# Second attention: the transposes that turn the row maxima, one per group in place of four

## The diff under test

For one group the maxima of all four query tiles lie side by side, (two parts) x (four heads) x (four tiles) = 32 columns, and one transpose turns them into 32 rows of 128. Before, four transposes turned 8 columns each into 8 rows of 512. ScalarE's copy is 32 x 128 in place of 8 x 512, each DMA reads 16 rows of 128 in place of 4 rows of 512 for the same four rows of `qa`, and VectorE reads `negmax` with heads ahead of tiles.

```diff
-        negmax_parts = sb("negmax_parts", [P, NT, 2 * H])
-        negmax_rows = sb("negmax_rows", [2 * GH, 2, T], F32R)
+        negmax_parts = sb("negmax_parts", [P, GROUPS, 2, GH * NT])
+        negmax_rows = sb("negmax_rows", [2 * GH * NT, 2, P], F32R)
...
                         sp.dma_start(qa[ROW_MAX + low::SLOT, g, :].bitcast(F32),
-                                     negmax_rows[GH * low:GH * (low + 1), g % 2, :].bitcast(F32)
+                                     negmax_rows[GH * NT * low:GH * NT * (low + 1), g % 2, :].bitcast(F32)
                                      ).then_inc(s["max_rows_in"], 16)
...
-                    copy(negmax_rows[:, n % 2], proj_ps[0][0:2 * GH, :]).then_inc(s["wgt_rows_ok"], 1)
+                    copy(negmax_rows[:, n % 2], proj_ps[0][0:2 * GH * NT, 0:P]).then_inc(s["wgt_rows_ok"], 1)
...
-                            parts = negmax_parts[:, :, 2 * GH * g:2 * GH * (g + 1)].rearrange("p t (two h) -> p t two h", two=2)
+                            parts = negmax_parts[:, g].rearrange("p two (h t) -> p two h t", t=NT)
+                            maxima = negmax[:, :, heads].rearrange("p t h -> p h t")
                             dve.wait_ge(s["unit_max"], level("unit_max", 2, b, GROUP_UNITS * (g + 1)))
-                            v.tensor_copy(parts[:, :, 0].bitcast(F32R), negmax[:, :, heads]).then_inc(s["wgt_step"], 1)
+                            v.tensor_copy(parts[:, 0].bitcast(F32R), maxima).then_inc(s["wgt_step"], 1)
                             dve.wait_ge(s["wgt_step"], level("wgt_step", 2, b, 2 * g + 1))
-                            v.tensor_tensor(parts[:, :, 1].bitcast(F32R), negmax[:, :, heads], parts[:, :, 0],
+                            v.tensor_tensor(parts[:, 1].bitcast(F32R), maxima, parts[:, 0],
                                             ALU.subtract).then_inc(s["wgt_step"], 1)
...
                     pe.wait_ge(s["wgt_step"], level("wgt_step", 2, b, 2 * (n + 1)))
-                    for t in range(NT):
-                        ins = nc.tensor.transpose(proj_ps[0][0:2 * GH, P * t:P * (t + 1)],
-                                                  negmax_parts[:, t, 2 * GH * n:2 * GH * (n + 1)], ident[:])
-                    ins.then_inc(s["wgt_turned"], 1)
+                    nc.tensor.transpose(proj_ps[0][0:2 * GH * NT, 0:P], negmax_parts[:, n].rearrange("p two k -> p (two k)"),
+                                        ident[:]).then_inc(s["wgt_turned"], 1)
```

## The computation

```python
qkv: (x @ W + b).reshape(B, T, 16, 8).transpose(0, 2, 1, 3)      # 16 heads of 8 channels
attn = einsum('bhqd,bhkd->bhqk', q, k) / sqrt(8)
attn = attn - slopes[None, :, None, None] * (T - 1 - arange(T))   # by the key's position
attn = where(tril, attn, finfo.min)
p = softmax(attn, axis=-1)
out = einsum('bhqk,bhkd->bqhd', p, v).reshape(B, T, 128) @ Wo + bo
```

## Where the time went without the edit

| what | value |
|---|---|
| median of 3 runs | 1655.65 us (1653.09 to 1657.77) |
| the profiled execution | 1643.52 us, span 1641.7 us |
| PE busy | 1459.5 us (89%) |
| DVE busy | 1038.8 us (63%) |
| ACT busy | 856.7 us (52%) |
| POOL busy | 562.6 us (34%) |
| mean granted TensorE clock, whole span | 0.885 |
| from 690 to 1180 us of the span | PE busy 61 to 64 of each 70 us, granted clock 0.68 to 0.78 |

### Profiler output for the unedited kernel

How to read it: one execution, slowest core, us unless ns; L and a number is a source line. 1 busy time by engine, 2 the same in 40 slices (tenths; PEclk the granted TensorE clock), 3 DMA queues, 4 the chain that set the end, 5 groups by cost and what they waited for, 6 DMA issues and landing times.

```text
span 1641.7 us, 32507 instructions
## 1 busy us (share of the span) xinstructions
PE 1459.5 (89%) x11178; PEld 871.2 (53%) x11178; DVE 1038.8 (63%) x2269; ACT 856.7 (52%) x1995; POOL 562.6 (34%) x737
## 2 busy tenths in 40 slices
PE   5889999999999868688999999998986999999997
PEld 3444444444444336355555555555545777777775
DVE  4766867668676649646556565565525677667665
ACT  4666666566666522145445454444544545555553
POOL 2655656556565514000000000000001555555555
PEclk9999999999999969559768787787877999999999
DMA  7100000000000000000000000000001000000000
GB/s 143 25 1 1 1 0 0 0 0 0 0 0 1 1 20 1 1 2 4 2 3 3 3 3 3 3 3 3 3 2 50 1 8 6 2 5 6 6 7 13
DMA packets 40258, 13.77 MB, mean 8 GB/s; under 512 B 23440, under 2 KB 39836, under 8 KB 40148
## 3 DMA queue, kind: packets, MB, share of 16 engines
q1 hardware_dynamic: 40148, 12.27, 3.3%
HBM read 9.64 MB, written 2.10 MB: 7 GB/s over the span
## 4 chain that ended last, share of the span: by engine, by line
PE 50%; issue 17%; DVE 16%; POOL 9%; ACT 4%; SPq 1%; DMA 1%; POOLq 0%; ACTq 0%; DVEq 0%
POOL act_lo L687 7%; PE proj_ps L1482 6%; PE proj_ps L1285 6%; PE unit_ps L1379 5%; PE unit_ps L1525 4%; PE proj_ps L1327 4%; PE proj_ps L1287 3%; PE proj_ps L1286 3%; PE unit_ps L1521 3%; DVE negmax L1051 2%; ACT probs L749 2%; DVE negmax L1166 2%; DVE delta L966 2%; PE score_ps L1525 2%; DVE qa L1130 1%
## 5 line engine op out<-in xcount | busy, mean ns | idle before, releaser
L629 POOL TENSOR_TENSOR on_diag<-probs,ident 128x256 f32<-128x256 f32 x256 | 186.7, 729 | 208.0 <-ACT probs L749 205.7
L749 ACT ACTIVATE probs<-unit_ps,negmax 128x128 f32<-128x128 f32 (+3 forms) x352 | 183.7, 533 | 77.0 <-DVE negmax L1051 75.9
L1166 DVE TENSOR_REDUCE negmax<-unit_ps 128x2 f32<-128x768 f32 (+3 forms) x160 | 132.3, 847 | 135.2 <-PE unit_ps L1525 135.2
L687 POOL TENSOR_TENSOR act_lo<-act_s,act_hi 128x512 fp32r<-128x512 f32 x128 | 164.1, 1289 | 144.7 <-ACT act_hi L884 144.5
L851 ACT ACTIVATE pt<-unit_ps 128x256 f32<-128x256 f32 (+1 forms) x192 | 114.4, 632 | 132.4 <-PE unit_ps L1525 129.9
L1051 DVE TENSOR_REDUCE negmax<-unit_ps 128x2 f32<-128x256 f32 (+3 forms) x176 | 141.8, 818 | 55.7 <-PE unit_ps L1379 50.5
L1379 PE MATMUL unit_ps<-k_all,q_all 64*128 64x128 f32 (+3 forms) x704 | 147.5, 497 | 0.0
L1238 DVE TENSOR_TENSOR act_f<-silu,unit_ps 128x512 f32<-128x512 f32 x144 | 97.5, 685 | 76.3 <-ACT silu L900 72.1
L1521 PE MATMUL unit_ps<-sub_bf 32*128 32x96 bf16 (+3 forms) x2816 | 114.7, 218 | 34.7 <-DVE qa L1130 26.3
L612 POOL TENSOR_TENSOR prstd<-pvar,power 128x4 f32<-128x4 f32 x32 | 32.3, 1009 | 329.3 <-DVE pvar L934 328.6
L900 ACT ACTIVATE silu<-unit_ps 128x512 f32<-128x512 f32 x144 | 85.2, 597 | 110.9 <-PE unit_ps L1287 104.4
(11 more groups left out here) (231 smaller groups left out, 3325.1 us busy)
## 6 DMA issues: line engine op xcount, KB each, us to landing
x<-in_L_attn_x SPq DMA_DIRECT2D x8, 256.0 KB, 4.6
out<-x SPq DMA_DIRECT2D x8, 256.0 KB, 2.3
qa<-negmax_rows SPq DMA_DIRECT2D x64, 8.0 KB
w_raw<-in_L_attn_P_q SPq DMA_DIRECT2D x1, 512.0 KB, 5.4
w_raw<-in_L_attn_P_k SPq DMA_DIRECT2D x1, 512.0 KB, 7.3
w_raw<-in_L_attn_P_v SPq DMA_DIRECT2D x1, 512.0 KB, 7.6
po_raw<-in_L_attn_P_o SPq DMA_DIRECT2D x1, 512.0 KB, 4.4
e_raw<-in_L_ffn_Wg SPq DMA_DIRECT2D x4, 128.0 KB, 2.3
```

The lines of the kernel that those rows point to most:

```text
L629: nc.gpsimd.tensor_tensor(on_diag[:, u % 2], probs[:, u % NU, :, P * t:P * (t + 1)], ident[:].unsqueeze(1).broadcast_to([P, 2, P]), ALU.mu ...
L687: nc.gpsimd.tensor_tensor(act_lo[:, n % NA, i], (act_s if n else act_f)[:, i], act_hi[:, n % NA, i].bitcast(F32), ALU.subtract).then_inc(s ...
L749: nc.scalar.activation(probs[:, u % NU, i, 0:w], score_units[u % NU][:, i, 0:w], ACT.Exp, bias=negmax[:, t, 2 * c + i:2 * c + i + 1], accu ...
L1166: v.tensor_reduce(negmax[:, t, GH * g + 2 * pair:GH * g + 2 * pair + 2], fill_ps(2 * (SLOTS * g + u))[:, :, at:at + P * (t + 1)], AX_X, AL ...
```

## On the chip

Change in run time: +1.0%.

| | before | changed |
|---|---|---|
| median | 1654.17 us (1645.03 to 1657.77, 6 runs) | 1669.14 us (1663.21 to 1675.75, 6 runs) |
| ratio | | 1.0101, 95% interval 1.0066 to 1.0136 |
| profiled span | 1641.7 us | 1674.0 us |
| granted clock, whole span | 0.885 | 0.848 |

What follows compares the result with a forecast made beforehand. TensorE was taken to bound the kernel where the change acts. Savings of 7.0 us (shorter copy, 24 groups) and 4 us (transposes, 8 last groups), together 11 us, gave 1644.5 us, 8 times in 10 between 1636 and 1653.

Steps and rivals of the forecast that it cites:

- the removed time is in a stage at a granted clock of about 0.78; I expect the clock to stay there: In the second attention's stage, TensorE's granted clock was expected to stay at about 0.78; no time was given for it.
- the saved transposes count little where ScalarE is busy: In three groups of four ScalarE first copies the values' result, so ending the transposes earlier doesn't move its maxima copy.
- the shorter copy is what reaches the projection: ScalarE's copy of the maxima shortens by 0.29 us, and only this reaches the projection in 24 groups: 7.0 us.
- the last group of each batch saves 0.5 us: No values' copy is ahead there and TensorE goes on to other work, so saved transposes count: 8 x 0.5 = 4 us.
- the sum of 11 us: Total predicted saving: 7.0 us from the shorter copy in 24 groups plus 4 us from the batches' last groups.
- the DMAs of 16 short rows cost nothing: DMAs before the next group's scores: landing 0.5 us beyond the slack in 32 groups would cost 16 us; held unlikely.
- the chain behind moves along and keeps its waits: After the maxima copy, the projection, its copy and qa move along with it and keep their waits; no separate size.

## Afterwards

### Why the prediction was wrong

It forecast 1644.5 us, between 1636 and 1653, with 0.77 for faster; measured were 1669.14 us against 1654.17 us, 1.0% slower.

**The main cause** is TensorE's clock. In the traces, from the first to the last transpose of the maxima, the changed kernel had a mean granted clock of 0.66 where the kernel before had 0.77, so about 375 us in place of 238 us at 1.2 GHz. That stretch grew from 517.8 to 551.5 us, 33.7 us, while what comes before and after it kept its length. These two executions lie further apart than the medians. By the clocks of all executions, the changed kernel typically spent 487 us of its whole span at the lower level and the kernel before 412 us, and at about 0.36 us lost for each such us that is 27 us, less 11 us won by shorter groups: an estimate of 16 us, where 15.0 us were measured.

**What lets the clock fall** are TensorE's waits of about 1 us, most of them for qa, the operand of the scores that VectorE finishes once in a group. With seven transposes that nobody reads put into these waits and ahead of two other steps near the end of each batch, the clock in the stretch was 0.93 in the changed kernel and 0.95 in the kernel before, it fell 5 times in either in place of 20 and 16 times, and they took 1559.80 and 1571.67 us. The filling is also more work. Three transposes for nothing at another place of the group, away from the waits, left 22 falls; but seven of them away from the waits were not tried.

**The step that failed** is "the removed time is in a stage at a granted clock of about 0.78; I expect the clock to stay there". It was put as an aside, with no price. The profile before already showed the stage switching between the levels. What the clock costs there, the changed kernel shows: a group takes 17.2 us with four fifths of it at the lower level against 12.3 us at the full clock, so one such group eats the saving of 14 groups. A term of that size belonged in the range, and its sign was open.

**That the saved transposes count little where ScalarE is busy** with the values' copy, and that the shorter copy is what reaches the projection, 0.29 us in each of 24 groups: right in mechanism and nearly in size. The copy went from 0.57 to 0.25 us, and such groups at the full clock from 12.66 to 12.32 us. **That the last group of each batch saves 0.5 us**, as no such copy is ahead there, was too much: with the waits filled, it went from 19.07 to 18.76 us, 0.31 us. The two misses nearly cancel, so the sum of 11 us is in part luck. With the waits filled in both, and the same median clock (0.941 and 0.942), the kernels differ by 11.9 us in their medians; with 4 runs each and ranges that overlap this is support, not proof of the number.

**That the DMAs of 16 short rows cost nothing:** right. TensorE's matmuls waited for them once, 0.7 us.

**That the chain behind moves along and keeps its waits:** true of the waits' length (0.93 us for qa, 0.96 us before), and just this is the trap. The waits kept their length but came at other moments.

**Why shorter groups run at the lower clock for longer** is shown only in part, and the cause stays open. In the traces the clock falls somewhat more often and, the larger part of it, stays down longer: 17.4 us on average at each of 20 falls, for 12.4 us at each of 16 before. It isn't that a denser TensorE is throttled more: in the two kernels with the waits filled TensorE is busy for 95% and 94% of the stretch, for 92% in the changed one, and their clock is the highest. It isn't only that the three transposes were work that held the clock: with none put back, but an idle wait of up to 0.5 us in their place in 22 groups, the kernel took 1653.31 us, 16 us less than the changed one, and the clock stayed down for 13.8 us on average. Nor is it shown to be only the length of the groups. The three transposes put back beside the one, with the short copy kept, gave 1631.45 us and 10.4 us at a fall; put at another place in the group, 1641.01 us and 9.8 us, although the groups at the full clock were in five of six cases no longer than in the changed kernel (12.78 and 12.77 us). The long copy alone put back gave 1663.78 us, not clear of the changed kernel's scatter. So idle time alone helped, and work helped more; whether by its amount or by its moment, no run tells. A rule that would have given the 0.66 ahead of the run was not found. The Trainium skill, page "TensorE: Matmul & The Clock Gate", section "What's actually happening", says that the clock follows how busy TensorE has been lately, and that the stretches over which this is judged run free of the kernel. By that rule, the same kernel should scatter, and it does: ten executions of the kernel with the idle wait ranged from 1627.26 to 1660.73 us, with clocks from 0.896 to 0.869.

### What to carry to other kernels

Where the granted clock of a stage is a mix of the two levels, its mean is no constant: before counting saved time there, look in narrow windows at what comes just ahead of each fall, and give the clock a term and a range of its own. Here waits of 1 us on TensorE that recur in every group cost far more than their length: those over 0.3 us sum to 41 to 46 us in the stage, and filling most of them won 84 and 109 us. So first close such waits, or put work that must be done anyway into them, and then shorten the rest: the change that lost 15 us here won 12 us by the medians once the waits were filled. And compare such kernels over several executions; a single profile of each differed by twice the medians' difference. With the clock of each execution at hand, the time at the lower level can be priced and taken out of the comparison.

### What was not expected of the hardware

- Seven transposes for nothing in each of 40 places made either kernel 5 to 7% faster: from 1669.14 to 1559.80 us and from 1655.34 to 1571.67 us. TensorE's own busy time went down with them, from 1500.9 to 1404.2 us in the profiled executions of the changed kernel.
- Once down, the clock stayed down for 10 us while TensorE was busy in every one of them, so a busy engine alone does not bring the clock back at once. What differs most between these kernels is how long it stays down (9.8 to 17.4 us on average where the waits are not filled), and less how often it falls (16 to 22 times).
- The same kernel on the same chip scatters with its clock: the kernel before from 1637.32 us at 0.889 to 1666.61 us at 0.868.
